# One accumulator for the window sums of a graph network, in place of two by parity of the tile

**Profiler page.** How to read it: one execution, slowest core, us unless ns; L and a number is a source line. 1 busy time by engine, 2 the same in 40 slices (tenths; PEclk the granted TensorE clock), 3 DMA queues, 4 the chain that set the end, 5 groups by cost and what they waited for, 6 DMA issues and landing times. The chain is left out here.

```text
span 7960.7 us, 98234 instructions
## 1 busy us (share of the span) xinstructions
PE 3925.4 (49%) x22250; PEld 3619.1 (45%) x22250; DVE 3299.3 (41%) x8047; ACT 2037.1 (26%) x3881; POOL 4704.5 (59%) x5007
## 2 busy tenths in 40 slices
PE   4544542653667665666433333433333555555266
PEld 3444441543666665665333333433333544444156
DVE  4333336766444445776322222322222311111575
ACT  1100101863333434996000000000000210010087
POOL 2777772642777775332577776477777277777254
PEclk8555565986666666887656555755555655555599
DMA  5767762532555554663111111111111244444254
GB/s 162 197 191 195 195 191 69 164 108 61 141 140 138 142 141 135 195 195 120 46 48 49 49 48 46 48 48 49 49 48 49 47 101 99 102 99 101 47 155 135
DMA packets 973175, 864.30 MB, mean 109 GB/s; under 512 B 350004, under 2 KB 837256, under 8 KB 972808
## 3 DMA queue, kind: packets, MB, share of 16 engines
q1 hardware_dynamic: 798344, 452.32, 20.5%
q0 software_dynamic: 159744, 356.39, 17.8%
q10 hardware_dynamic: 14976, 54.53, 2.1%
HBM read 669.20 MB, written 193.56 MB: 108 GB/s over the span
## 5 line engine op out<-in xcount | busy, mean ns | idle before, releaser
L773 POOL DMA_INDIRECT sum_rows<-tab_row,sum_idx x1664 | 1574.4, 946 | 631.5 <-issue 470.7
L910 DVE TENSOR_TENSOR acc<-acc,sum_pA 128x128 f32 x4160 | 993.6, 289 | 1782.7 <-PE sum_pA L807 1610.3
L392 PE MATMUL l_pK<-l_winr,l_hotT 128*128 128x128 f32 (+2 forms) x4992 | 1126.5, 398 | 923.6 <-ACT l_hotT L434 372.4
L392 PEld LDWEIGHTS l_pK<-l_winr,l_hotT 128*128 128x128 f32 x4992 | 1074.2, 327 | 1016.9 <-issue 458.0
L807 PE MATMUL sum_pA<-sum_hot,sum_rows 128*128 128x128 f32 x3328 | 773.3, 426 | 1497.9 <-DMA sum_rows<-tab_row,sum_idx 1458.8
L807 PEld LDWEIGHTS sum_pA<-sum_hot,sum_rows 128*128 128x128 f32 x3328 | 719.6, 328 | 1551.5 <-issue 791.1
L374 POOL DMA_INDIRECT l_rows<-tab_ax,l_idx x832 | 829.0, 996 | 316.4 <-issue 235.4
L374 POOL DMA_INDIRECT l_rows<-tab_qv,l_idx x832 | 788.8, 948 | 316.2 <-issue 219.1
L374 POOL DMA_INDIRECT l_rows<-tab_wh,l_idx x832 | 787.6, 947 | 316.2 <-issue 235.4
L807 PE MATMUL sum_pA<-sum_hot,sum_wrow 128*128 128x128 f32 x4992 | 724.0, 305 | 359.0 <-DVE sum_hot L261 237.5
L384 PE MATMUL l_pT<-ident,l_hot 128*128 128x128 f32 x2520 | 587.1, 410 | 555.5 <-DVE l_hot L261 555.2
(11 more groups left out here) (235 smaller groups left out, 4439.9 us busy)
## 6 DMA issues: line engine op xcount, KB each, us to landing
spill<-l_rows SPq DMA_DIRECT2D x312, 512.0 KB, 3.6
sum_rows<-spill SPq DMA_DIRECT2D x312, 512.0 KB
l_winr<-tab_k SPq DMA_DIRECT2D x840, 64.0 KB
sum_line<-src_lo ACTq DMA_DIRECT2D x104, 512.0 KB, 4.5
l_winr<-tab_b SPq DMA_DIRECT2D x840, 32.0 KB
sum_rows<-tab_row,sum_idx POOLq DMA_INDIRECT x1664
l_winr<-tab_er SPq DMA_DIRECT2D x840, 2.0 KB
l_rows<-tab_qv,l_idx POOLq DMA_INDIRECT x832
```

Source lines behind the costliest of these rows:

```text
L392: last = nc.tensor.matmul(pK[:, b, u, :], hotT[:, b, u, :], winr[:, b * TB + u, :], start=True, stop=True)
L773: nc.gpsimd.indirect_dma_start(rows[:, u, :], None, tab_row, bass.IndirectOffsetOnAxis(idx[:, u:u + 1], 0)).then_inc(s_rows[b], 16)
L910: nc.vector.tensor_tensor(acc[:, u % 2, bass.ds(at, P)], acc[:, u % 2, bass.ds(at, P)], pA[:, b, u, :], ALU.add).then_inc(s_add, 1)
```

**Old kernel.**

| what | before |
|---|---|
| time, median of three runs | 7962.23 us |
| time of the profiled execution, its span | 7962.44 us, 7960.7 us |
| busy PE, DVE, ACT, POOL | 49%, 41%, 26%, 59% |
| DVE, additions to `acc` | 4160, 993.6 us busy, 289 ns each |
| idle of DVE before them | 1782.7 us, of it 1610.3 until PE |
| first aggregation: memset to first copy of its sums | 1388.5 to 1723.3 us |
| last node phase: first copy to end of the span | 7904.1 to 7960.7 us |

**Computes.**

```python
# layer 0, attention by head
msg = v[src] * sa[:, :, None]
agg = jax.ops.segment_sum(msg, dst, num_segments=n).reshape(n, HID)
...
# layer 1, weighed by an edge's weight
norm = dinv[row_f] * ew_f * dinv[col_f]
msg = xt[row_f] * norm[:, None]
out = jax.ops.segment_sum(msg, col_f, num_segments=n)
...
# layer 2, twice: rows are scaled before and after
msg = h[row] * norm[:, None]
out = jax.ops.segment_sum(msg, col, num_segments=n)
...
# layer 3, attention by head
msgs = alpha[:, :, None] * jnp.transpose(Wh, (1, 0, 2))[row]
out = jax.ops.segment_sum(msgs, col, num_segments=n)
```

**Change tried.**

`acc` loses its dimension of two. The semaphore begins at one in place of two, so that each addition waits for its predecessor. Memset and copy are of half the size, and a node block needs one turning matmul where it had two. Where the softmax used the second half of `acc` as room, it gets tiles of its own.

```diff
-        acc = sb("acc", [P, 2, ROWS])
+        acc = sb("acc", [P, ROWS])
...
-                    dlo, dhi = acc[:, 0, 0:T], acc[:, 1, 0:T]
+                    dlo, dhi = acc[:, 0:T], acc[:, T:2 * T]
...
-                room = acc[:].rearrange("p k n -> p (k n)")
-                same = room[:, 0:CE + 1]
-                brk = room[:, CE + 1:2 * CE + 2]
+                same = acc[:, 0:CE + 1]
+                brk = sb(L + "brk", [P, CE + 1], fp32, cx)[:]
                 lg = sb(L + "lg", [P, CE], fp32, cx)
-                fw = room[:, 2 * CE + 2:3 * CE + 2]
+                fw = sb(L + "fw", [P, CE], fp32, cx)[:]
...
                                 dve.wait_ge(s_add, n * TB + u + 1)
-                                nc.vector.tensor_tensor(acc[:, u % 2, bass.ds(at, P)], acc[:, u % 2, bass.ds(at, P)],
+                                nc.vector.tensor_tensor(acc[:, bass.ds(at, P)], acc[:, bass.ds(at, P)],
                                                         pA[:, b, u, :], ALU.add).then_inc(s_add, 1)
...
-                        nc.vector.memset(acc[:], 0.0).then_inc(s_add, 2)
+                        nc.vector.memset(acc[:], 0.0).then_inc(s_add, 1)
...
-                accs = sb(L + "accs", [P, 2, GB * P], fp32, cx)
+                accs = sb(L + "accs", [P, GB * P], fp32, cx)
...
-                                nc.scalar.activation(accs[:], acc[:, :, bass.ds(g * (GB * P), GB * P)], ACT.Copy
+                                nc.scalar.activation(accs[:], acc[:, bass.ds(g * (GB * P), GB * P)], ACT.Copy
                                                      ).then_inc(s_stage, 1)
...
-                                for k in range(2):
-                                    last = nc.tensor.matmul(pA[:, u, :], accs[:, k, u * P:(u + 1) * P], ident[:],
-                                                            start=k == 0, stop=k == 1 and own is None)
+                                last = nc.tensor.matmul(pA[:, u, :], accs[:, u * P:(u + 1) * P], ident[:],
+                                                        start=True, stop=own is None)
```

**Estimate beforehand.** The prediction took DVE's loop to bound two head-weighted aggregations and the edge-weighted one. It added 255 us for dependent additions to 7962 us and took off 50 us of savings: about 8165 us, range 8070 to 8290.

**Effect.** The edit cost 4.2% of the run time.

The kernel after takes 8297.03 us (median of 8 runs, 8294.15 to 8302.37), the kernel before 7962.28 us beside it (8 runs). The ratio is 1.042, with a 95% interval of 1.0409 to 1.0432: 335 us slower. The forecast had the direction, but put 8165 us in a range that ended at 8290.

A forecast was written before the change was run, and what follows sets the result against it.

The forecast's parts named there:

- DVE bounds three of the five aggregations: Two head-weighted aggregations and the edge-weighted one, 104 batches each: no slack in DVE's loop, 190 to 320 us more, middle 255.
- it is hidden where rows are gathered by index: Two aggregations gathering by index: DVE waits for transfers, so the longer additions are hidden but for the last batches.
- The size of a dependent step: Additions waiting for their predecessor: 0.04 to 0.10 us between end and start, 0.6 to 1.0 us more a batch.
- What spaced the additions before: Head-weighted aggregation before the change: eight overlapping additions of 289 ns fill 2.00 us, a start every 0.244 us.
- The rival named: DVE's additions: register work hides the wait, only savings of 50 us remain, 7912 us; chance of a faster kernel 0.06.
- The savings: Smaller memsets, copies and fewer turning matmuls in aggregations and node phases: about 50 us less in all.
- the first four node phases: Copies and turning matmuls there: perhaps 15 to 25 us less together, as DVE holds most of their groups.
- The last node phase: Seven groups, copy and matmuls in series: half a copy and one of three matmuls per block go, 17 us less.
- The memsets: Half of each 10.7 us memset goes, counted in three aggregations whose rows don't come by gather: 16 us less.
- The sum: Whole kernel: 7962 + 255 - 50 = about 8165 us; chance of slower 0.91.

**Why the forecast had the direction and missed the size.**

The kernel adds each tile's sums to its accumulator on DVE, the vector engine, in 4160 additions in five aggregations. The main cause of its 335 us more: each addition into the single accumulator waits for its predecessor, in a loop that DVE bounds, and the wait stands ahead of the register operation that computes the window's column. With the wait alone put into the kernel before, two accumulators kept, the time rose from 7960.4 to 8397.4 us. Additions that started 0.23 us apart start 0.42 us apart in the changed kernel, and three of five aggregations became 130 to 135 us longer each, 104 batches of eight additions in each. Moved onto the addition itself, the same wait cost far less: the changed kernel then took 8044.9 us in place of 8297.0.

- **That DVE bounds three of the five aggregations, and that nothing there hides a longer addition:** right, but for some 7 us in the aggregation that weighs by edge. DVE waits for PE, the matmul engine, for 5.0, 4.1 and 3.5 us in these three after the change. The cost is the difference between the changed kernel and one with its savings alone, that is with the smaller memset, copies and turning matmuls, but with two accumulators and the old waits (7880.7 us; it leaves the odd tiles' sums out): 469.3 - 329.5, 702.6 - 570.0 and 457.7 - 317.4, together 413 us. The second of them is the least, 132.6 us against 139.8 and 140.3; there the profile of the kernel before puts 43.9 us of DVE's idle time ahead of additions down to PE and 43.9 us to issue (no wait that the profile shows), and of the changed one 1.3 and 84.4 us, so that the sum hardly moved. The total difference of these kernels is 8297.0 - 7880.7 = 416 us.
- **That it is hidden where rows are gathered by index:** right. These two aggregations went from 1131.3 and 1130.7 to 1134.1 and 1133.9 us, with 36 us more of busy DVE in each.
- **The size of a dependent step:** this failed. The forecast took 0.04 to 0.10 us between an end and the next start from operations of DVE that wait for each other in the second aggregation, hence 0.6 to 1.0 us a batch and 190 to 320 us in all. Measured were 0.131 us, 1.3 us a batch and 416 us. Those operations have no register operation between wait and start (in the trace the one with the gap of 0.04 us carries its wait itself, and the one with 0.10 us has a semaphore instruction of 21 ns ahead of it); an addition has one, since its window's column lies in a register. With the wait moved from that register operation to the addition itself, additions started 0.32 us apart, and the kernel took 8044.9 us, not 8297.0. Of the gap, 0.098 us went with the register operation and 0.033 us stayed with the wait on the addition. The next operation in the very timeline that the forecast read had it: the small product of weights behind the reduction (its wait stands ahead of a register operation as well) started at 3401.72 us, 0.12 us after the reduction's end at 3401.04 + 0.56:

```profile
3401.72 0.17 DVE L900 TENSOR_TENSOR sum_wedge<-sum_wedge,score 128x8 f32<-128x8 f32 x1
```

- **What spaced the additions before:** the forecast read 0.244 us from a batch of 2.00 us; every second batch filled 1.89 us, and the usual spacing was 0.23 us. From there, too, the step to 0.42 is larger. The rival named, that register work between the additions hides the wait and the kernel gets faster (7912 us), fell: here 0.131 us were left between end and start with the register operation behind the wait, and 0.033 us with all register work ahead of it.
- **The savings:** forecast 50 us, measured 80 us, with additions and waits left as before. The term that was too small is that of the first four node phases, 15 to 25 us: the stretches from their first to their last copy alone became 46 us shorter. The forecast had argued that DVE holds most of their groups. But DVE itself waits for the turning matmuls there, 45.7 us in six waits in the second node phase before the change, so that what the copy and the matmuls save there shortens the phase. The last node phase came nearly as forecast: 56.6 us from its first copy to the end before, 40.9 us with the savings alone, 15.7 us less against 17 forecast. The memsets gave 5.3 and 5.2 us in the aggregations that weigh by head and 2.8 us in the one that weighs by edge, 16 us forecast for the three.
- **The sum:** 255 us of cost were 416, and 50 us of saving were 80. The errors of 161 and 30 us partly cancel, and leave the 132 us between 8165 and 8297. With the measured 0.131 us in the forecast's own sum, 7 x (0.420 - 0.244) x 312 = 384 us, it would have come to 8296 us. That would have been luck, as cost and saving would both have stood some 30 us too low.

The Trainium skill, page "VectorE: DVE Perf Modes", section "The DRAIN you can't avoid", says that eight copies with a semaphore after each took as long as with one after the last alone, 13.88 us, so that the semaphore cost nothing extra. That doesn't hold in this case: with as many semaphores, but each of 312 x 8 additions of 0.289 us waiting for its predecessor and not for the one before it, the loops cost 416 us more, and 164 us (8044.9 - 7880.7) even with the address computed ahead of the wait and one register operation fewer for each addition. The measurement decides. The same section says that an operation that isn't held starts before its predecessor has finished; that agrees with the kernel before, 0.23 us from start to start at 0.289 us each.

The parts don't add exactly: 7960.4 + 437.0 - 79.7 = 8317.7 us, and the change gives 8297.0. A step was 0.43 us with the wait alone and 0.42 us in the changed kernel, and a batch of eight 3.29 and 3.23 us, which is 19 us over 312 batches. The waiting register operation is the longer one wherever there are two accumulators, with or without the new wait (mostly 53 to 57 ns, 46 ns with one); that choosing between them is the reason isn't shown.

**What to carry to other kernels.**

What two accumulators by turns bought here is distance: they let an operation start while its predecessor is busy. Before giving that up, take the new interval as duration + semaphore + all that the engine's sequencer must do between wait and operation (here 0.289 + 0.033 + 0.098 = 0.420 us), and read the last term from an operation that has register work behind its wait too. Where a dependent operation has an address from a register, put the wait on the operation and not on the address. Here that edit, with the register operation that the compiler then fused away, gave 252 us of the 335 lost, and 46 us in the kernel with two accumulators.

**What the runs showed of the hardware that was not expected.**

- A register operation between wait and start cost DVE 0.098 us in series (steps of 0.420 and 0.322 us); with the semaphore wait carried by the addition itself, it started 0.033 us after its predecessor's end.
- Additions of 128x128 that may overlap started 0.199 us apart with one register operation each and the wait on the addition, and mostly 0.23 us apart with two and the wait on the second.
- The granted clock of TensorE fell from 0.97 to 0.78 in the first aggregation (means over the stretch between the two levels, 1.2 and 2.4 GHz), where the same 1664 records of matmuls were spread over 469 us in place of 335. Spread over 383 us, with the wait moved onto the addition, they had 0.99. PE's busy time rose by 70 us, but DVE's waits for it were 5.0 us in all, so that this cost at most 5 of the 134.5 us there.
